# Two transformer layers on eight cores: triangles merged in the first attention, row and column groups in the second, first weights by head

## The chip, the cores and the metric

The kernel runs on the 8 cores of one Trainium2 chip (two dies of four cores). Every core runs the same program on its own data; nothing is sent between cores. The metric is device microseconds of the slowest core. Engines are called PE (TensorE matmul), PEld (its weight loads), DVE (VectorE), ACT (ScalarE), POOL (GpSimd) and SP (SyncE, which issues all DMAs). SBUF is the working memory of 128 partitions, PSUM the 8 accumulator banks of 128 x 512 float32.

## What is computed

Two post-norm layers over x of 4 x 512 tokens x 512 features, cut from the reference:

```python
# attention of layer 0: 32 query heads, 8 key/value heads of 128, rotary, window of 128
q, k = rope((x @ wq).reshape(B,S,32,128)), rope((x @ wk).reshape(B,S,8,128))
allowed = (j <= i) & (j > i - 128)
out0 = softmax(where(allowed, q k^T * 128**-0.5, min)) v @ wo
x = layernorm(x + out0);  x = layernorm(x + ffn0(x))      # ffn: silu(x w1 + b1) * (x w2 + b2) @ w3 + b3
# attention of layer 1: 32 heads of 16, scores / 16 + slope_h * (j - i), causal
q, k, v = split(x @ w_attn + b_attn)
out1 = softmax(where(j <= i, q k^T / 16 + slopes * (j - i), -inf)) v @ w_proj + b_proj
x = layernorm(x + out1);  x = layernorm(x + ffn1(x))
```

## The kernel before

Each pair of cores has one batch entry. Both compute layer 0 for all 512 tokens (4 tiles of 128); from the attention of layer 1 on each core keeps its own 256 tokens (two tiles). Matrix products run in three terms: each operand is split into a rounded high part and the rest, and a product is high x high + high x low + low x high (`three`). So each weight matrix has a cast (L389) and a subtraction (L391) on POOL, each 1024 columns wide per half of a load, except the first two loads (`kv0`, `q0`), which ACT and DVE split. Loads go through the two halves of `stage` in the order of the list `LOADS`.

**Layer 0, attention.** `l0_step(n)` runs for n = 0 to 8; step n does the front of key/value group n (4 query heads) and the back of group n-1. Each engine has the order of its work written out by hand. On PE a step has k, v and four q projections (12 products of 512 columns each), `scores` for four heads (12 products each, of 256 or 128 columns), `transposes` of the probabilities (7 blocks of 128 x 128 a head), the transposes of v, `pv` for four heads (12 products each, shaped as the scores), and `wo_tile` 0 to 3 (12 products of 512 columns each). ACT swaps halves for the rotary embedding (`swap`), rounds high parts (`high`, `pT_high`, `aT_high`) and takes exponentials (`exps`, L1053). DVE does the rotary products (`rotate`, L1294 to L1296), the low parts (L1273), and for each head `mask` (L1317: add the mask, take the minimum of the negated scores, four instructions, mostly 128 x 256), `normalise` (L1328 reciprocal, L1332: four multiplications in SBUF by the reciprocal sums), and `accumulate` (L1365). A score tile of 128 queries has 256 columns: the older block of 128 keys, of which a triangle is allowed, and the block of the queries themselves, of which the other triangle is allowed.

**Layer 1, attention.** 48 units of score tiles of 128 x 512: a unit is two heads for the first own tile (2 x 256 keys) or one head for the second (512 keys). A head has only 16 rows of k, so two heads and three terms are stacked by DMA to 96 rows (`stack`, on SP, 24 transfers a chunk of 8 heads) and one product does all three terms. The loop runs unit by unit: `l1_transposes` (L817, four blocks), `l1_scores` of unit u+3 (L804), `l1_pv` of unit u-2 (L836: the transposed probabilities are the stationary operand, 64 columns of v move, and each product is two instructions). DVE masks (L1515) and copies every other transposed unit (L1525), ACT takes exponentials (L1156) and copies the others. Keys of chunks 2 and 3 and queries of chunks 1 to 3 are projected inside the loop, and the projection, residual and layernorm of the first own tile lie in its last chunk.

Layernorms use `bn_stats` and a Newton root of 12 small linked DVE instructions (L1447 to L1453).

Of the kernel before, what the change touches and what calls it, by code (L numbers as in the profile page):

```python
# [15 lines left out]
P = 128  # L16
# [12 lines left out]
PV = 64  # L29
GR = 4  # L30
# [6 lines left out]
RSQRT_MAGIC = 1597463007.0  # L37
# [11 lines left out]
EARLY = 2  # L49
SLOT = {name: slot for name, slot, _ in LOADS}  # L50


def build(nc, x, xT, weights, b12, b12_rows, battn, bias_rows, rope, mask0, rel, ident, headscale, out):
# [3 lines left out]
    with ctx:  # L57
# [3 lines left out]
        def sem(name):  # L61
# [12 lines left out]
        v1 = sb("v1", [P, TT, HID + PV - D1])  # L74
        pT_hl = sb("pT_hl", [P, 2, 2, 7 * P], f32r)
# [12 lines left out]
        negmax = sb("negmax", [P, 8])  # L88
        sums = sb("sums", [P, 8])
# [14 lines left out]
        probs = probs_all[:, :].rearrange("p (a i k) -> p a i k", i=4, k=256)  # L104
        probs1 = probs_all[:, :].rearrange("p (a k) -> p a k", a=4)
        cos_t, sin_t = tables[:, 0:SEQ], tables[:, SEQ:2 * SEQ]
        mask_t = tables[:, 2 * SEQ:3 * SEQ].rearrange("p (a k) -> p a k", a=2)
        bv_row, q_raw = tables[:, 0:HID], tables[:, HID:HID + OWN]
        work_all = work[:, :, :].rearrange("p a k -> p (a k)")
        pT1 = work_all[:, 0:3 * 512].rearrange("p (a k) -> p a k", a=3)  # L110
# [4 lines left out]
        nat = work_all[:, 3 * 512:3 * 512 + 2 * HID].rearrange("p (a k) -> p a k", a=2)  # L115


        pT_all = pT_hl[:, :, :, :].rearrange("p l b k -> p (l b k)")
        k1 = ((aT_h[:, 0:2, OWN:SEQ], aT_l[:, 0:2, OWN:SEQ]),
              tuple(pT_all[:, a:a + SEQ].rearrange("p (a k) -> p a k", a=2) for a in (2048, 2048 + SEQ)))  # L120
        q1_h, q1_l = aT_h[:, 2:4, OWN:SEQ], aT_l[:, 2:4, OWN:SEQ]
        k_stack = tuple(b[:, :, :, :].rearrange("p l b k -> p (l b) k") for b in (k_hl, q_hl))
        q_stack = (v_hl[:, :, :, :, :].rearrange("p b l (e t) d -> p (b l) e (t d)", e=2),
                   pT_all[:, 0:2048].rearrange("p (r e q) -> p r e q", r=PAIRS, e=2))
# [3 lines left out]
        SC, PJ = bank[0:3], bank[3]  # L128

        s_ident = sem("identity_loaded")  # L130
        s_rope = sem("rotary_and_mask_loaded")
# [9 lines left out]
        s_high0 = sem("first_weights_high_done")  # L141
        s_split = [sem(f"weights_split{i}") for i in range(2)]
# [11 lines left out]
        s_s_free = [sem(f"score_bank_free{i}") for i in range(2)]  # L154
# [9 lines left out]
        s_q = sem("q_ready")  # L164
        s_vT = sem("vT_copied")
        s_v_h = sem("v_high_done")
        s_v = sem("v_ready")
        s_masked = sem("scores_masked")
        s_exp = sem("exp_done")
        s_p = sem("probs_ready")  # L170
# [1629 lines left out]
```

## Time and profile before

| | |
|---|---|
| times of three runs | 631.38 us median (630.77 to 636.83) |
| profiled execution, slowest core (5) | span 631.1 us; no time of its own beside the span is given for it |
| spans of the eight cores | 613.8 to 631.1 us |
| busy PE, PEld | 541.9 us (86%), 476.0 us (75%) |
| busy DVE, ACT, POOL | 482.0 us (76%), 277.6 us (44%), 219.1 us (35%) |
| HBM | 36.38 MB read, 58 GB/s over the span |

The span is the time from the first to the last instruction. A busy PE is not PE at its peak: the duration of a product holds the time in which it drains, so the price of one in a stream is the distance between two starts. Shares of the chain tell which engine's work, or wait, ended last at each step.

### The profile page before, as it was taken

The page shows a single profiled execution, that of the slowest core. Times are in us where ns is not written, and L with a number is a line of the kernel's source. Part 1 is how long each engine was busy: PE and PEld are TensorE (multiplying, and loading weights), DVE is VectorE, ACT ScalarE, POOL GpSimd, SP SyncE. Part 2 cuts the span into 40 slices and gives each one's busy share as a digit, 9 for nine tenths or more (in the row PEclk, how much of TensorE's full clock was granted, in tenths as well). Part 3 has the DMA queues.
Part 4 walks back from the last instruction along what each step waited for, and adds up shares of the span by engine and source line. Part 5 has one row for each costly group of instructions (what it writes and reads, how often), then busy time and mean ns, then how long its engine had stood idle before and what let it go on. Part 6 is the DMA issues. An engine that isn't in the chain of part 4 may idle for free.

```text
span 631.1 us, 9261 instructions; the slowest of 8 cores (613.8 to 631.1 us)
## 1 busy us (share of the span) xinstructions
PE 541.9 (86%) x3184; PEld 476.0 (75%) x3184; DVE 482.0 (76%) x1099; ACT 277.6 (44%) x708; POOL 219.1 (35%) x140
## 2 busy tenths in 40 slices
PE   3955689699599899899699879869899899999994
PEld 2743678588488788788588768758798788999983
DVE  2689878868876888888976886985988664757675
ACT  3423535355265356355355435341122264758410
POOL 0578402620802541641710530453654204440010
PEclk9988879899999899899989989989999898999998
DMA  8643110201202211212120220123031055543000
GB/s 199 179 154 131 40 61 3 99 12 57 84 18 66 68 34 67 68 34 66 68 68 1 68 68 0 34 69 115 1 113 39 19 134 137 143 122 101 2 0 33
DMA packets 19629, 43.79 MB, mean 69 GB/s; under 512 B 3328, under 2 KB 8064, under 8 KB 19456
## 3 DMA queue, kind: packets, MB, share of 16 engines
q1 hardware_dynamic: 19584, 43.21, 22.6%
q8 instruction: 25, 0.41, 0.3%
q14 instruction: 20, 0.16, 0.1%
HBM read 36.38 MB, written 0.52 MB: 58 GB/s over the span
## 4 chain that ended last, share of the span: by engine, by line
DVE 43%; PE 35%; issue 8%; ACT 7%; DMA 3%; SPq 2%; DVEq 1%; ACTq 0%
DVE probs L1332 11%; PE bank L454 8%; PE bank L456 8%; PE bank L455 8%; DVE probs L1317 5%; DVE work L1296 5%; DVE work L1295 4%; PE bank L836 4%; ACT probs L1053 3%; DVE work L1294 3%; DVE pT_hl L1273 3%; SPq L318 2%; PE bank L817 2%; ACT work L1013 2%; DVE xn L1365 2%
## 5 line engine op out<-in xcount | busy, mean ns | idle before, releaser
L1013 ACT ACTIVATE work<-bank 64x512 f32<-64x512 f32 (+1 forms) x112 | 66.4, 593 | 60.3 <-PE bank L456 32.6
L1053 ACT ACTIVATE probs<-probs,negmax 128x256 f32<-128x256 f32 (+1 forms) x128 | 60.5, 475 | 69.7 <-DVE negmax L1317 67.8
L389 POOL CAST wq_h<-stage 128x1024 fp32r<-128x1024 f32 x22 | 27.7, 1261 | 160.8 <-PE bank L456 157.3
L454 PE MATMUL bank<-xT_h,wq_h 128*128 128x512 f32 (+1 forms) x200 | 75.1, 376 | 7.9 <-DVE work L1294 5.6
L1332 DVE TENSOR_SCALAR probs<-probs,recips 128x256 f32<-128x256 f32 (+1 forms) x128 | 73.7, 638 | 1.1
L455 PE MATMUL bank<-xT_l,wq_h 128*128 128x512 f32 (+1 forms) x200 | 73.3, 366 | 0.0
L456 PE MATMUL bank<-xT_h,wq_l 128*128 128x512 f32 (+1 forms) x200 | 73.0, 365 | 0.0
L454 PE MATMUL bank<-wo_h,aT_h 128*128 128x512 f32 x152 | 63.3, 416 | 0.0
L455 PE MATMUL bank<-wo_l,aT_h 128*128 128x512 f32 x152 | 60.8, 400 | 0.0
L456 PE MATMUL bank<-wo_h,aT_l 128*128 128x512 f32 x152 | 60.7, 399 | 0.0
L592 PE MATMUL bank<-ident_t,probs 128*128 128x128 f32 x224 | 35.2, 305 | 29.1 <-DVEq L1349 15.8
L391 POOL TENSOR_TENSOR wo_l<-stage,wo_h 128x1024 fp32r<-128x1024 f32 x24 | 57.8, 2407 | 1.9
L1013 ACT ACTIVATE q_hl<-work 128x512 fp32r<-128x512 f32 x32 | 20.2, 632 | 83.5 <-DVE work L1296 83.5
L391 POOL TENSOR_TENSOR wq_l<-stage,wq_h 128x1024 fp32r<-128x1024 f32 x22 | 55.0, 2501 | 1.8
L1317 DVE CUSTOM_DVE_ANT_0 probs<-bank,tables 128x256 f32<-128x256 f32 (+1 forms) x128 | 44.7, 386 | 12.9 <-DVE negmax L1317 9.9
L592 PEld LDWEIGHTS bank<-ident_t,probs 128*128 128x128 f32 x224 | 29.0, 158 | 33.7 <-issue 32.7
L454 PE MATMUL bank<-pT_hl,v_hl 128*128 128x256 f32 (+1 forms) x128 | 38.0, 297 | 17.2 <-DVE xn L1365 17.2
L454 PEld LDWEIGHTS bank<-xT_h,wq_h 128*128 128x128 f32 x200 | 40.0, 200 | 14.1 <-issue 5.8
L836 PEld LDWEIGHTS bank<-v,work 128*128 128x128 f32 x384 | 49.7, 194 | 1.2
L836 PE MATMUL bank<-v,work 128*128 128x64 f32 x384 | 48.5, 270 | 0.0
L1515 DVE CUSTOM_DVE_ANT_0 probs<-bank,rel_t 128x512 f32<-128x512 f32 (+1 forms) x64 | 33.6, 552 | 18.9 <-issue 13.5
L389 POOL CAST wo_h<-stage 128x1024 fp32r<-128x1024 f32 x24 | 25.7, 1070 | 63.6 <-issue 33.4
(144 smaller groups left out, 1453.2 us busy)
## 6 DMA issues: line engine op xcount, KB each, us to landing
stage<-in_w_q SPq DMA_DIRECT2D x16, 512.0 KB, 4.4
stage<-in_w_o SPq DMA_DIRECT2D x16, 512.0 KB, 3.6
stage<-in_w_kv SPq DMA_DIRECT2D x16, 256.0 KB, 2.9
stage<-in_w_down SPq DMA_DIRECT2D x4, 512.0 KB, 4.0
q_hl<-pT_hl SPq DMA_DIRECT2D x24, 64.0 KB, 2.0
probs<-in_xT SPq DMA_DIRECT2D x4, 256.0 KB, 5.4
xn<-in_x SPq DMA_DIRECT2D x1, 1024.0 KB, 8.7
stage<-in_w_up0a SPq DMA_DIRECT2D x2, 512.0 KB, 3.7
```

What stands on the lines that cost most here:

```text
L389: nc.gpsimd.tensor_copy(w_h[key][:, part], src).then_inc(s_high, 1)
L391: nc.gpsimd.tensor_tensor(w_l[key][:, part], src, word(w_h[key][:, part]), ALU.subtract) \
L454: nc.tensor.matmul(out_ap, ah, bh, start=first, stop=False, skip_group_check=skip)
L455: nc.tensor.matmul(out_ap, ah, bl, start=False, stop=False, skip_group_check=skip)
L456: return nc.tensor.matmul(out_ap, al, bh, start=False, stop=last, skip_group_check=skip)
L592: last = nc.tensor.transpose(T[b][:, k * P:(k + 1) * P], probs[:, h % 2, i, c0:c0 + P], ident_t[:, :])
L836: last = nc.tensor.matmul(O[g % 2][:, to:to + PV], pT1[:, u % 3, at:at + P], v1[:, j, H * D1:H * D1 + PV], start=j == 0, stop=j == keys - 1)
L1013: return nc.scalar.activation(dst, src, ACT.Copy)
L1053: nc.scalar.activation(probs[:, h % 2, i, lo:256], probs[:, h % 2, i, lo:256], ACT.Exp, bias=negmax[:, col:col + 1], scale=-1.0, accum_out ...
L1317: nc.vector.tensor_tensor_reduce(out=probs[:, h % 2, i, lo:256], in0=S[i // 2][:, (i % 2) * 256 + lo:(i % 2) * 256 + 256], in1=mask_t[:, i ...
L1332: last = nc.vector.tensor_scalar(pr, pr, recips[:, c0 + i:c0 + i + 1], None, ALU.mult)
L1515: last = nc.vector.tensor_tensor_reduce(out=probs1[:, u % RING, cols], in0=SC[u % 3][:, cols], in1=rel_t[:, XK:ROW] if which else rel_t[:, ...
```

## The change

1. **Layer 0, scores and softmax.** The mask becomes a merge: the two triangles allowed of a 256-column score tile fill one square of 128 columns (`merge`: a predicated copy for each pair of tiles in PSUM, then one maximum for each pair). Exponentials are taken 128 wide and read PSUM. The scaling by the reciprocal sums moves to ACT (`scale_probs`; DVE keeps the reciprocal, `invert_sums`). Four blocks are transposed a head instead of seven; DVE then multiplies them by the two triangles (`pT_mask`), and the high and low parts are made from that copy. Banks and written orders of all engines change with it.
2. **First loads by head.** The keys' half of `kv0`, x, then the first of four heads of `q0`, tables, the second head. DVE and ACT split the keys' half and two heads, POOL the rest. SP waits for splits before the last two heads and before `kv1`.
3. **POOL** splits all weights in pieces of 256 columns, a cast and a subtraction for each.
4. **Layer 1.** No stacking: each of the three terms is a product of 32 rows, the terms of two units alternating in different row groups. In `l1_pv` v (32 columns, padded with zeros) is the stationary operand and the transposed probabilities move (128 columns), four head pairs in four column groups of one bank. The output is thus transposed already; reciprocals are spread over rows by POOL, transposed by PE and multiplied in. All keys and queries are projected ahead of the loop, which runs by two units. The projection of the first own tile stands behind the last transposes of the loop, its residual and layernorm behind the loop on DVE.
5. **Filling work** on PE: 20 products ahead of the first projection, 24 transposes ahead of the first layernorm's.
6. The Newton root has 2 instructions a step and token tile instead of 3 a step.

```diff
             load_half("kv0", 0)
+            for c in range(HC):
+                load_x(c)
+            load_q0(0)
+            for dst, src in ((cos_t, rope[0]), (sin_t, rope[1])):
+                sp.dma_start(dst, src).then_inc(s_rope, 16)
+            load_q0(1)
             load_half("kv0", 1)
...
+            sp.wait_ge(s_split[0], 1)
+            load_q0(2)
+            sp.wait_ge(s_split[1], 1)
+            load_q0(3)
+
+            sp.wait_ge(s_split[1], 2)
             load("kv1")
...
+                for a in range(part.start, part.stop, 256):
+                    piece, raw = slice(a, a + 256), src[:, a - part.start:a - part.start + 256]
+                    highs[0] += 1
+                    nc.gpsimd.tensor_copy(w_h[key][:, piece], raw).then_inc(s_high, 1)
+                    pool.wait_ge(s_high, highs[0])
+                    last = nc.gpsimd.tensor_tensor(w_l[key][:, piece], raw, word(w_h[key][:, piece]), ALU.subtract)
...
+                def merge(h):
+
+                    if n == h == 0:
+                        dve.wait_ge(s_mask, 16)
+                    for b in range(2):
+                        dve.wait_ge(s_s[b], 4 * n + h + 1)
+                        dve.sem_inc(s_seen["dve"], 1)
+                        nc.vector.copy_predicated(S_pair[b][:, :, 1, :],
+                                                  older_t.bitcast(i32).unsqueeze(1).to_broadcast([P, 2, P]),
+                                                  S_pair[b][:, :, 0, :]).then_inc(s_merged, 1)
+                    for b in range(2):
+                        col = (h % 2) * 4 + 2 * b
+                        dve.wait_ge(s_merged, 8 * n + 2 * h + b + 1)
+                        nc.vector.tensor_reduce(negmax[:, col:col + 2], S_pair[b][:, :, 1, :], mybir.AxisListType.X, ALU.max,
+                                                negate=True).then_inc(s_masked, 1)
...
+                def pT_mask(n, h):
+                    b, use = t_at(n, h)
+                    dve.wait_ge(s_t[b], use + 1)
+                    dve.sem_inc(s_seen["dve"], 1)
+                    blocks = T[b][:, :].rearrange("p (i k) -> p i k", k=P)
+                    raw = pT_raw[:, h % 2]
+                    nc.vector.tensor_tensor(raw[:, :, 0, :], blocks, same_T.unsqueeze(1).to_broadcast([P, TT, P]), ALU.mult)
+                    nc.vector.tensor_tensor(raw[:, 0:TT - 1, 1, :], blocks[:, 1:, :],
+                                            older_T.unsqueeze(1).to_broadcast([P, TT - 1, P]), ALU.mult).then_inc(s_pT_raw, 1)
...
+                def scale_probs(n, h):
+
+                    act.wait_ge(s_recip, 4 * n + h + 1)
+                    c0 = (h % 2) * 4
+                    for i in range(TT):
+                        pr = probs[:, h % 2, i, :]
+                        last = nc.scalar.activation(pr, pr, ACT.Copy, scale=recips[:, c0 + i:c0 + i + 1])
+                    last.then_inc(s_p, 1)
...
+                after(pe, s1_masked, 2 * d - 2)
+                pieces = len(heads_of(2 * d))
+                for i in range(pieces):
+                    for term in range(3):
+                        for u in (2 * d, 2 * d + 1):
+                            H, which, cols = heads_of(u)[i]
+                            rows, own = slice(u % 4 * PR, (u % 4 + 1) * PR), slice(which * P, (which + 1) * P)
+                            low_q = q1_l[H % 2][rows, c, OWN + own.start:OWN + own.stop]
+                            last = nc.tensor.matmul(
+                                SC[u % 4][:, cols], low_q if term == 2 else q1_h[rows, c, H % 2, own],
+                                (k1_l if term == 1 else k1_h)[rows, c, 0:YK if which else XK],
+                                start=term == 0, stop=term == 2)
+                last.then_inc(s1_s, 2)
...
+                for e, j in blocks:
+                    for r in range(PAIRS):
+                        at = (e * 2 + j if kind == 0 else j) * P
+                        v = (c * PAIRS + r) * 3 * D1 + e * D1
+                        last = nc.tensor.matmul(out_ap[r * PR:(r + 1) * PR, own], v_pad[:, j, v:v + PR],
+                                                pT_ring[(4 * n + r) % RING][:, at:at + P],
+                                                start=kind == e == j == 0, stop=(kind != 1) and (e, j) == blocks[-1],
+                                                skip_group_check=True)
...
+            for d in range(DUOS):
+                if d + 2 < DUOS:
+                    l1_scores(d + 2)
+                l1_transposes(2 * d)
+                l1_transposes(2 * d + 1)
+                if d % 2 == 0 and d > 0:
+                    n = d // 2 - 1
+                    l1_pv(n)
+                    if n % 3 == 2:
+                        l1_recip_transposes(n // 3, 0)
+                    if n == QUADS - 3:
+                        l1_recip_transposes(CH - 1, 0)
+            l1_proj(0, range(CH))
+            l1_pv(QUADS - 1)
+            l1_recip_transposes(CH - 1, 1)
+            l1_proj(1, range(CH - 1))
             own_transposes(0)
+            l1_proj(1, (CH - 1,))
```

The new order of a step from n = 2 on:

- PE: k, pv of (n-1, head 1), q0, transposes (n-1, 3), pv (n-1, 2), v, q1, pv (n-1, 3), scores 0, q2, wo 0, scores 1, wo 1, transposes 0, q3, transposes of v, scores 2, wo 2, transposes 1, wo 3, scores 3, pv (n, 0), transposes 2
- ACT, from the first exponentials: exps 0, swap 3, scale 0, high 3, exps 1, swap 4, pT_high 0, v_high, scale 1, exps 2, high 4, scale 2, pT_high 1, exps 3, aT_high 0, pT_high 2
- DVE, from the first merge: merge 0, aT_low (n-1, 3), rot_low 2, invert 0, rotate 3, merge 1, accumulate 0, pT_mask 0, rot_low 3, pT_low 0, invert 1, accumulate 1, merge 2, v_low, rotate 4, invert 2, rot_low 4, accumulate 2, pT_mask 1, accumulate 3, merge 3, pT_mask 2, pT_low 1

## Rows read from the trace of the kernel before

**Rows 1.** The page, chain that ended last, by line.

```profile
DVE probs L1332 11%; PE bank L454 8%; PE bank L456 8%; PE bank L455 8%; DVE probs L1317 5%; DVE work L1296 5%; DVE work L1295 4%; PE bank L836 4%; ACT probs L1053 3%; DVE work L1294 3%; DVE pT_hl L1273 3%; SPq L318 2%; PE bank L817 2%; ACT work L1013 2%; DVE xn L1365 2%
```

**Rows 2.** Windows by stage: us, busy by engine (instructions), granted clock, DMA, GB/s.

```profile
17.30:97.20 79.90, 57.98 (x270) 49.47 (x271) 64.14 (x109) 32.51 (x80) 41.69 (x28) 0.87 0.35 108
...
147.90:198.60 50.70, 44.18 (x249) 38.67 (x249) 40.65 (x89) 23.99 (x62) 18.67 (x12) 0.97 0.16 53
198.60:245.30 46.70, 44.49 (x251) 38.35 (x250) 39.50 (x90) 23.95 (x62) 18.88 (x12) 0.96 0.17 57
...
393.20:436.50 43.30, 34.79 (x191) 30.25 (x190) 33.26 (x70) 16.15 (x43) 21.30 (x12) 0.88 0.24 80
436.50:515.00 78.50, 71.83 (x452) 65.12 (x451) 61.71 (x144) 19.38 (x45) 28.58 (x18) 0.96 0.17 48
515.00:600.00 85.00, 83.20 (x669) 79.02 (x667) 55.30 (x176) 54.15 (x154) 20.30 (x12) 0.98 0.39 106
```

**Rows 3.** Timelines of POOL and DVE: start, us, engine, instruction, count.

```profile
38.18 2.37 POOL L391 TENSOR_TENSOR wo_l<-stage,wo_h 128x1024 fp32r<-128x1024 f32 x1
...
44.67 1.28 POOL L391 TENSOR_TENSOR wkv_l<-stage,wkv_h 128x512 fp32r<-128x512 f32 x1
...
38.30 6.43 DVE L1332 TENSOR_SCALAR probs<-probs,recips 128x128 f32<-128x128 f32 x4
...
321.28 1.08 DVE L1332 TENSOR_SCALAR probs<-probs,recips 128x128 f32<-128x128 f32 x4
```

**Rows 4.** Waits of PE, whole span: us in total, times, longest.

```profile
PE bank L454 <- DVE xn L1365: 17.2, 4, 4.3
```

**Rows 5.** Timeline of PE in the ninth step, idle time in brackets.

```profile
426.27 1.73 PE L592 MATMUL bank<-ident_t,probs 128*128 128x128 f32 x7 [5.47 <-DVE pT_hl L1273]
```

**Rows 6.** Timeline of PE in a steady step.

```profile
292.35 0.22 PE L454 MATMUL bank<-k_hl,q_hl 128*128 128x128 f32 x1
...
293.76 0.93 PE L592 MATMUL bank<-ident_t,probs 128*128 128x128 f32 x7
294.44 0.48 PE L454 MATMUL bank<-wo_h,aT_h 128*128 128x512 f32 x1
...
297.28 0.39 PE L454 MATMUL bank<-xT_h,wq_h 128*128 128x512 f32 x1
```

**Rows 7.** Groups by shape, 147.9 to 393.2 us: count, busy us, mean ns.

```profile
L1332 DVE TENSOR_SCALAR probs<-probs,recips 128x256 f32<-128x256 f32 x60 | 29.9, 555 | 0.0
L1317 DVE CUSTOM_DVE_ANT_0 probs<-bank,tables 128x256 f32<-128x256 f32 x60 | 23.7, 421 | 6.3 <-DVE negmax L1317 6.3
L1273 DVE TENSOR_TENSOR q_hl<-work,q_hl 128x512 fp32r<-128x512 f32 x20 | 19.5, 975 | 2.9
L1273 DVE TENSOR_TENSOR pT_hl<-bank,pT_hl 128x512 fp32r<-128x512 f32 x20 | 13.7, 686 | 1.5
```

**Rows 8.** Timeline of PE in the loop of layer 1.

```profile
507.56 0.64 PE L804 MATMUL bank<-k_hl,v_hl 96*128 96x512 f32 x3
...
586.15 0.61 PE L817 MATMUL bank<-ident_t,probs 128*128 128x128 f32 x4
586.51 0.48 PE L804 MATMUL bank<-q_hl,pT_hl 96*128 96x512 f32 x1
586.83 1.00 PE L836 MATMUL bank<-v,work 128*128 128x64 f32 x8
587.67 0.61 PE L817 MATMUL bank<-ident_t,probs 128*128 128x128 f32 x4
...
597.68 0.61 PE L817 MATMUL bank<-ident_t,probs 128*128 128x128 f32 x4
```

**Rows 9.** Groups by shape, 500 to 631 us.

```profile
L1515 DVE CUSTOM_DVE_ANT_0 probs<-bank,rel_t 128x512 f32<-128x512 f32 x32 | 21.8, 685 | 10.3 <-PE bank L804 5.3 <-issue 4.9
```

**Rows 10.** Timelines of PE and DVE: first query projection, first mask of step 1.

```profile
17.30 0.80 PE L454 MATMUL bank<-xT_h,wq_h 128*128 128x512 f32 x1 [2.24 <-DVE wq_l L1273]
...
94.44 0.28 DVE L1317 CUSTOM_DVE_ANT_0 probs<-bank,tables 128x128 f32<-128x128 f32 x1
```

More of the change, by code:

```diff
@@ L1069, in aT_high @@
                     copy(aT_h[:, h, :], O[h % 2][:, :]).then_inc(s_aT_h, 1)
-                if front and n != 1:
+                if not back:
+                    swap(0, 0)
+                    first_queries_high(1)
+                    swap(0, 1)
+                    high(0, 0)
+                    swap(0, 2)
+                    high(0, 1)
+                    high(0, 2)
+                    exps(0)
+                    swap(0, 3)
+                    exps(1)
+                    swap(0, 4)
+                    scale_probs(0, 0)
+                    high(0, 3)
+                    v_copy()
+                    pT_high(0, 0)
+                    scale_probs(0, 1)
+                    v_high()
+                    high(0, 4)
+                    exps(2)
+                    swap(1, 0)
+                    pT_high(0, 1)
+                    scale_probs(0, 2)
+                    exps(3)
+                    aT_high(0, 0)
+                    high(1, 0)
+                    pT_high(0, 2)
+                    return
@@ new lines, in l0_step @@
+                if not front:
+                    return
+                high(n, 2)
+                exps(0)
+                swap(n, 3)
+                scale_probs(n, 0)
+                high(n, 3)
+                exps(1)
+                swap(n, 4)
+                pT_high(n, 0)
+                v_high()
+                scale_probs(n, 1)
+                exps(2)
+                high(n, 4)
+                scale_probs(n, 2)
+                pT_high(n, 1)
+                exps(3)
+                aT_high(n, 0)
@@ L1109, in ffn_tanh @@
+                pT_high(n, 2)
             def ffn_tanh(f, m):
@@ new lines, in l0_step @@
+                rotate(n, 2)
+                merge(0)
+                aT_low(n1, 3)
+                rot_low(n, 2)
+                invert_sums(n, 0)
+                rotate(n, 3)
+                merge(1)
+                accumulate(0)
+                pT_mask(n, 0)
+                rot_low(n, 3)
+                pT_low(n, 0)
+                invert_sums(n, 1)
+                accumulate(1)
+                merge(2)
+                v_low()
+                rotate(n, 4)
+                invert_sums(n, 2)
@@ L1428, in ln_tile_stats @@
+                rot_low(n, 4)
+                accumulate(2)
+                pT_mask(n, 1)
+                accumulate(3)
+                merge(3)
+                pT_mask(n, 2)
+                pT_low(n, 1)
             def ln_tile_stats(k, t):
```

1088 lines of the change are left out of this document (538 added, 550 removed).

## The prediction

> **What bounds the kernel now.** I read the chain of waits by line first, then the windows by stage, then the timelines of the engines in one step, last the groups by shape for prices. The chain is led by one line that computes almost nothing: L1332, the scaling of probabilities on DVE, with 11% of the span [rows 1]. The windows cut the run into a start (17.3 to 97.2 us), six full steps of layer 0 (97.2 to 393.2: four of 50.7 and two of 46.7 us, one of each shown), its end, the feed-forward stage with the projections of layer 1, the loop of layer 1, and the tail [rows 2]. Three stages have three limits.
>
> In the start DVE is busy 64.14 of 79.90 us and POOL 41.69; in a full step they are busy 40.65 and 18.67 of 50.70, and PE 44.18 [rows 2]. The timelines show why DVE is slow where POOL works: four multiplications by reciprocals take 1.08 us when POOL is idle and 6.43 when POOL subtracts 1024 columns for 2.37 us at a time [rows 3]. PE waits behind that: four waits of up to 4.3 us each before a `pv` [rows 4] and 5.47 us in the ninth step [rows 5]. So layer 0 is bound by DVE held up by POOL, with PE close behind.
>
> The loop of layer 1 is another thing: PE is busy 83.20 of 85.00 us, DVE only 55.30 and ACT 54.15 [rows 2]. A unit takes 1.52 us on PE from start to start: four transposes 0.36, the scores 0.32, `pv` 0.84 [rows 8].
>
> **Part by part.** Everything is set against the profiled execution, span 631.1 us. The median of the runs is 631.38, so what lies around the span is below half a microsecond and I carry none. Gains are negative.
>
> *Start, -22.* From the first query product at 17.30 to the first mask of step 1 at 94.44 [rows 10] are 77.1 us. (a) The first query product waits for a split of the whole first query load; that load is 1 MB behind 1.5 MB, and a head of it is a quarter. By its share of the 17.3 us it is ready 3 to 5 us earlier: -4, bounds 0 and -6 (0 if x, not the weights, arrives last). SP now waits for splits before the last two heads and before `kv1`, and `kv1`, `ident`, `q1`, x and all later loads are queued behind those waits; POOL's splits and through them `k(1)` and `q(1, 0)` wait for that. I cost it at nothing, since these projections stand after some 20 us of other work on PE; without that cover it costs the two loads' flight, some 5 us. (b) Four scalings between 1.08 and 6.43 [rows 3] go from DVE, mean of the ends 3.75, so 15.0; `pT_mask` comes, 0.69 for 512 columns out of PSUM [rows 7] and some 0.55 for 384, 4 x 1.24 = 5.0: -10. (c) DVE's other instructions that read only SBUF (two in each rotation, the low parts) mean 0.98 for 512 columns against 0.69 for those out of PSUM [rows 7]; in the start, with POOL busy half the time, some 16 of them lose about 0.5 each with POOL's 1024-column pieces: -8, bounds 0 and -12. A subtraction of 512 columns takes 1.28, of 1024 2.37 [rows 3], so one of 256 some 0.73.
>
> That a whole POOL instruction is waited for is what 6.43 beside 2.37 suggests. The Trainium skill, "SBUF — State Buffer", section "Who interferes with whom", says so outright: DVE and GpSimd share a pair of ports under an exclusive lock, held for the instruction, and the loser blocks. If the two shared bandwidth instead, cutting the pieces would give nothing and (c) would go: the sum would be 8 us higher. The trace agrees with the lock as far as rows 3 go.
>
> *Full steps, -26.* PE's floor: ten projections at 2.84, eight times 1.41 for scores and `pv` (same shapes), four times 0.68 for seven transposes and 0.39 for four of v [rows 6]: 42.8 us; with four blocks a head instead of seven 41.6. DVE: 40.65 [rows 2], less the scalings (29.9 us for 60 of 80 in 4.8 steps, with the narrower fourth 2.0 a head [rows 7]: 8.0), plus `pT_mask` 4.9, plus `pT_low`, which becomes one instruction of 896 columns out of SBUF (by the row of 0.98 for 512 [rows 7] 0.5 more a head, 1.9; below, nothing): 39.5, and some 2 less for shorter waits behind POOL, 37.5. No row shows a predicated copy. Merge against mask is four instructions of 256 columns each way, 0.42 each [rows 7]: nothing; if the copy takes two passes, 3.4 a step; if the maxima without accumulator reads are cheaper, -1. I take nothing, for the shape is that of the row. ACT takes 16 scalings of 128 columns; even at 0.42 each that is 6.7 on top of 24.0 [rows 2], and its exponentials become narrower: no bound, but it stands in the written order.
>
> Neither floor is reached, because of that order. q3 ends 30.5 us after the step's start (eight projections, five times 1.41, two transposes). Behind it on ACT stand `swap 4` and only then `pT_high 0`, together 2.4, and `pT_low 0` and all of DVE's list after it wait for them. That list is 13.9 us by the prices above, 15 with short waits for POOL, and ends with `pT_low 1`, which `pv(n, 1)` needs 2.84 after the next step's start: 30.5 + 2.4 + 15 - 2.84 = 45. So the step is 45 us, bounds 41.6 and 49. Four times 5.7 and twice 1.7: -26, bounds -46 and -2.
>
> *End of layer 0, -6.* PE's 5.47 us before the last transposes [rows 5] is a scaling under POOL's splits; ACT's scaling and `pT_mask` leave about 1.5 of it: -4. The window's granted clock is 0.87 to 0.88 here and in the start, 0.96 to 0.98 elsewhere [rows 2]; the fall follows the waits and I take -2 for their going. Bounds -2 and -9.
>
> *Feed-forward and projections, -2.* PE is busy 71.83 of 78.50 [rows 2], so no more than 6.7 can go. The fill of 24 transposes and the shorter root touch only that gap. Bounds -6 and +2 (two instructions a tile instead of three for two tiles are more instructions, each of which may wait for POOL).
>
> *Loop of layer 1, -18.* From the first scores to the last transposes 507.56 to 597.68, 90.1 us [rows 8]. Two units together now cost PE: transposes 0.72; scores six products, at 2.84 / 12 = 0.24 each 1.42 one after the other, 0.71 if the two row groups overlap; `pv` 16 instructions, at 0.105 [rows 8] 1.68 in turn, 0.42 if the four column groups overlap. Sum 3.82 or 1.85, against 3.04 now. No row shows products in groups of rows or columns. DVE: two masks at 0.69 [rows 9] and 1.17 copies at 0.69, 2.2. I take overlap, since halfway between the ends, 2.8, is still close to DVE's own figure, and add 0.4 for hand-overs: 2.6, times 24 is 62.4. Keys of chunks 2 and 3 and three query chunks lie before the loop now but cost PE the same: 2 x 2.84 + 3 x 1.41 = 9.9. 72.3 against 90.1: -18. Bounds: 2.2 a pair (-27) and 3.82 (+12). POOL's new work there (spreading reciprocals, parts of the output) has 12 us a chunk to hide in.
>
> The Trainium skill, "TensorEngine Tiling (Array Packing)", section "Key Properties", speaks against this part: changing the tiling mode, not only the tile, drains the engine. Scores, transposes and `pv` are three modes. No run here shows a drain; the duration of a product beyond its distance, 0.39 against 0.24, would be one: 0.15. With 2.5 changes a pair PE would be at 2.2 and the sum some 5 us higher.
>
> *Tail, +2.* The first own tile's projection (2.84 [rows 6]) stands ahead of the last `pv`, and its layernorm on DVE ahead of the other tile's output, where both were inside the loop: +3; shorter roots give 1 back. Bounds 0 and +4.
>
> Sum: -22 - 26 - 6 - 2 - 18 + 2 = -72, so 559 us.
>
> **Rivals.** (1) *Hand-overs, not the port, make the step*: `scores` to `merge`, `exps`, `invert`, `scale`, `transposes`, `pT_mask`, `pT_high`, `pT_low`, `pv` now change engine eight times a head where mask and scaling were on one. Then a step stays at 49: -14, -2, -3, -2, -18, +2, sum -37, 594 us. For it: a step of 46.7 exists already, with DVE busy 39.50. Against: two heads are in flight. (2) *The groups don't overlap*: 24 x 3.82 + 9.9 = 101.6, +12 instead of -18, 589 us; PE would be the bound again. (3) *Both floors are reached*: steps of 41.6, pairs of 2.2, -46 and -27: 529 us. Against: the written order above. (4) *Slower: POOL becomes the bound.* A step has 20 pieces, 40 instructions where it had 10 to 12. By the 0.73 above and half of it for a cast the pieces take 22 us. If each instruction now waits for a DVE instruction that holds the port, 0.8 us, 32 more: 55 us a step, 8 steps 10 us over mine, 639 us. It delays from 0.56 us of wait an instruction and is slower than before from some 0.78. Against: a subtraction of 512 took 1.28 beside a working DVE [rows 3], little over half of 2.37.
>
> **How the numbers follow.** Forecast (559) 0.65; hand-overs (594) 0.10; no overlap (589) 0.08; floors (529) 0.12; POOL (639) 0.05. The bounds of steps, start and loop, taken two at a time, give 532 to 600, which takes in rivals 1 and 2 and leaves out 3 and 4, 0.17. A measurement of this kernel tells about 1% from no change. All but POOL lie over 1% faster: 0.93 with 0.02 for a sum of several ends near zero, and 0.05 slower.
>
> **What would show it.** L1332's successor must be gone from DVE and the chain shared by PE and DVE; a step's window 45 us with DVE busy near 38 and POOL near 22; waits of PE at most 2 to 3 us, before scores 3 or `pv(n, 1)`; the first merge of step 1 near 72 us; in the loop 2.6 us a pair with DVE over 80% busy and the four products of a column group starting within one product's time. Starts 0.1 us or more apart, one after the other, would show rival 2; POOL busy without gaps rival 4; gaps on both PE and DVE in a step rival 1.

## The result and the profile after

The changed kernel takes 550.6 us (median of 4 runs, 549.5 to 551.2) beside 631.2 of the kernel before: a ratio of 0.871, 95% interval [0.867, 0.876]. The forecast was 559. The profiled execution spans 548.4 us on core 2, 82.7 less than before; my terms gave 72. In some executions pairs of cores run for 140 to 160 us of layer 0 at a granted clock of 0.81, with the same program as the others (cores 0 and 1 in the profile of e1, cores 6 and 7 in that of e5), so the times below are medians of the executions that this lengthens least; in e6 and e7 it stands in all of them, and the loop of layer 1 is read there on the cores whose clock is 1.00.

The chain of waits of after, by engine and by line, answers to [rows 1]:

```profile
PE 71%; DVE 15%; ACT 8%; issue 3%; DMA 2%; SPq 0%; DVEq 0%; ACTq 0%
PE bank L522 19%; PE bank L524 18%; PE bank L523 18%; PE bank L891 4%; PE bank L877 3%; ACT work L1080 3%; PE bank L917 2%; DMA stage<-in_w_q 2%; PE bank L676 2%; ACT pT_hl L1080 2%; DVE work L1427 1%; DVE work L1426 1%; DVE q_hl L1399 1%; ACT q_hl L1080 1%; DVE work L1424 1%
```

DVE led it before with a line that computed almost nothing; now three lines of matrix products lead it (L522 to L524, the three terms). The windows by stage, cut at the first query product, at the first merge (L1447) of steps 1, 2 and 3, of steps 5 and 6, and at the first scores and the last transposes of the loop of layer 1, with columns as in [rows 2]:

```profile
15.32:69.23 53.91, 47.71 (x242) 40.42 (x243) 41.21 (x70) 31.77 (x83) 42.38 (x60) 0.88 0.39 115
69.23:114.50 45.27, 43.26 (x239) 37.37 (x238) 35.95 (x61) 26.95 (x74) 40.95 (x61) 0.96 0.29 93
114.50:158.08 43.58, 41.50 (x237) 35.48 (x236) 36.56 (x62) 26.85 (x74) 39.15 (x57) 1.00 0.23 75
244.63:287.83 43.20, 41.41 (x237) 35.38 (x236) 34.49 (x61) 26.86 (x74) 22.70 (x33) 1.00 0.20 64
439.24:511.26 72.02, 69.66 (x796) 53.09 (x796) 56.71 (x174) 55.82 (x163) 24.68 (x46) 0.98 0.11 34
511.26:548.40 37.14, 26.74 (x153) 20.84 (x153) 24.45 (x73) 5.68 (x16) 2.59 (x2) 0.93 0.04 15
```

DVE fell from 40.65 us a step to 34.5 to 36.6, the four waits before a `pv` of [rows 4] are gone, and PE, at 41.5 of 43.5, is now the fullest engine. By stage, the profiled executions (core 5 of before, core 2 of after):

| stage | before | after | change | predicted |
|---|---|---|---|---|
| to the first mask or merge of step 1 | 94.4 | 69.2 | -25.2 | -22 |
| six steps (to that of step 7) | 296.1 | 262.0 | -34.1 | -26 |
| end of layer 0, feed-forward, projections | 117.1 | 108.0 | -9.1 | -8 |
| loop of layer 1 | 90.1 | 72.0 | -18.1 | -18 |
| tail | 33.4 | 37.1 | +3.7 | +2 |

Core 5 of before, on which I read all terms, was slow in the start: the other seven cores reach the first mask of step 1 at 82.9 to 88.9 us, the cores of after reach the first merge at 66.4 to 69.4. On the medians of the eight cores the start gives 18.1 us, the six steps 33.2, the next stage 7.9, the loop 19.4, and the tail costs 3.8.

What is left of a step beyond PE's 41.5 is read in the timelines of ACT, DVE and PE in step 4 (start, duration, line; the bracket is the idle time before it and what ended it):

```profile
213.12 1.20 ACT L1080 ACTIVATE work<-bank 64x512 f32<-64x512 f32 x2 [3.03 <-PE bank L524]
214.34 0.95 ACT L1080 ACTIVATE pT_hl<-ring 128x896 fp32r<-128x896 f32 x1
```

```profile
211.07 0.55 DVE L1468 TENSOR_TENSOR ring<-bank,tables 128x384 f32<-128x384 f32 x1
...
215.33 1.28 DVE L1399 TENSOR_TENSOR pT_hl<-ring,pT_hl 128x896 fp32r<-128x896 f32 x1 [3.11 <-ACT pT_hl L1080]
...
222.05 0.78 DVE L1399 TENSOR_TENSOR q_hl<-work,q_hl 128x512 fp32r<-128x512 f32 x1 [0.37 <-ACT q_hl L1080]
...
227.61 1.41 DVE L1399 TENSOR_TENSOR pT_hl<-ring,pT_hl 128x896 fp32r<-128x896 f32 x1
```

```profile
222.88 0.33 PE L522 MATMUL bank<-k_hl,q_hl 128*128 128x128 f32 x1 [1.40 <-DVE q_hl L1399]
```

ACT does `swap` 4 the moment the fourth query is there, then `pT_high` 0, whose input has lain ready since DVE's triangles ended at 211.6. DVE stands 3.11 us for it. PE pays before scores 3 (`q_hl`), by its waits over the whole span (total, times, longest):

```profile
PE bank L522 <- DVE q_hl L1399: 12.9, 8, 2.7
PE bank L676 <- ACT probs L1136: 6.0, 8, 3.0
```

### The profile page after: what moved, and what is told of

The parts are those of the page before. It is cut to its first block, busy times and chain, and to the rows that moved or that the text cites. A ratio compares the mean times of both kernels' runs of the same rounds, so it can differ in the third digit from the quotient of the medians.

```text
span 548.4 us, 9632 instructions; the slowest of 8 cores (542.1 to 548.4 us)
## 1 busy us (share of the span) xinstructions
PE 507.4 (93%) x3304; PEld 429.0 (78%) x3304; DVE 419.6 (77%) x879; ACT 297.4 (54%) x803; POOL 327.0 (60%) x490
## 4 chain that ended last, share of the span: by engine, by line
PE 71%; DVE 15%; ACT 8%; issue 3%; DMA 2%; SPq 0%; DVEq 0%; ACTq 0%
PE bank L522 19%; PE bank L524 18%; PE bank L523 18%; PE bank L891 4%; PE bank L877 3%; ACT work L1080 3%; PE bank L917 2%; DMA stage<-in_w_q 2%; PE bank L676 2%; ACT pT_hl L1080 2%; DVE work L1427 1%; DVE work L1426 1%; DVE q_hl L1399 1%; ACT q_hl L1080 1%; DVE work L1424 1%
## 5 line engine op out<-in xcount | busy, mean ns | idle before, releaser
L428 POOL CAST wq_h<-stage 128x256 fp32r<-128x256 f32 x92 | 48.9, 532 | 82.9 <-PE bank L524 72.3
L1080 ACT ACTIVATE work<-bank 64x512 f32<-64x512 f32 (+3 forms) x105 | 60.7, 579 | 48.1 <-PE bank L524 38.7
L430 POOL TENSOR_TENSOR wo_l<-stage,wo_h 128x256 fp32r<-128x256 f32 x96 | 78.6, 818 | 7.7
L430 POOL TENSOR_TENSOR wq_l<-stage,wq_h 128x256 fp32r<-128x256 f32 x92 | 76.6, 833 | 7.4
L522 PE MATMUL bank<-xT_h,wq_h 128*128 128x512 f32 (+1 forms) x200 | 73.8, 369 | 0.8 <-DVE wq_l L1399 0.8
L524 PE MATMUL bank<-xT_h,wq_l 128*128 128x512 f32 (+1 forms) x200 | 71.9, 359 | 0.0
L522 PE MATMUL bank<-wo_h,aT_h 128*128 128x512 f32 x152 | 61.5, 404 | 0.4 <-DVE aT_l L1399 0.4
L428 POOL CAST wo_h<-stage 128x256 fp32r<-128x256 f32 x96 | 57.1, 595 | 6.9 <-PE bank L524 6.9
L524 PE MATMUL bank<-wo_h,aT_l 128*128 128x512 f32 x152 | 60.0, 395 | 0.0
L1399 DVE TENSOR_TENSOR pT_hl<-ring,pT_hl 128x896 fp32r<-128x896 f32 x32 | 40.9, 1279 | 24.7 <-ACT pT_hl L1080 22.7
L1126 ACT ACTIVATE probs<-bank,negmax 128x128 f32<-128x128 f32 x128 | 45.2, 365 | 18.3 <-DVE negmax L1453 18.3
L522 PE MATMUL bank<-k_hl,q_hl 128*128 128x256 f32 (+1 forms) x128 | 37.8, 295 | 12.9 <-DVE q_hl L1399 12.9
L1136 ACT ACTIVATE probs<-probs,recips 128x128 f32<-128x128 f32 x128 | 40.9, 390 | 8.8 <-DVE recips L1459 8.4
L522 PEld LDWEIGHTS bank<-xT_h,wq_h 128*128 128x128 f32 x200 | 39.0, 195 | 6.3 <-DVE wq_l L1399 1.5
L524 PEld LDWEIGHTS bank<-xT_h,wq_l 128*128 128x128 f32 x200 | 38.8, 194 | 5.8
L523 PEld LDWEIGHTS bank<-xT_l,wq_h 128*128 128x128 f32 x200 | 39.1, 195 | 4.7
L430 POOL TENSOR_TENSOR wkv_l<-stage,wkv_h 128x256 fp32r<-128x256 f32 x46 | 39.0, 847 | 3.7
L522 PE MATMUL bank<-pT_hl,v_hl 128*128 128x256 f32 (+1 forms) x128 | 37.3, 291 | 3.8 <-DVE pT_hl L1399 3.8
```

The lines of the kernel that those rows point to most:

```text
L428: nc.gpsimd.tensor_copy(w_h[key][:, piece], raw).then_inc(s_high, 1)
L430: last = nc.gpsimd.tensor_tensor(w_l[key][:, piece], raw, word(w_h[key][:, piece]), ALU.subtract)
L522: nc.tensor.matmul(out_ap, ah, bh, start=first, stop=False, skip_group_check=skip)
L523: nc.tensor.matmul(out_ap, ah, bl, start=False, stop=False, skip_group_check=skip)
L524: return nc.tensor.matmul(out_ap, al, bh, start=False, stop=last, skip_group_check=skip)
L1080: return nc.scalar.activation(dst, src, ACT.Copy)
```

## The experiments

Labels e1 to e12. "Step 1" is the first merge or mask of step 1, "six steps" the time from there to that of step 7, both of the profiled core (e1: core 6). The diffs are cut to the lines that matter.

| kernel | us | ratio to before [95%] | step 1 | six steps |
|---|---|---|---|---|
| before | 631.2 | 1 | 94.4 | 296.1 |
| after | 550.6 | 0.871 [0.867, 0.876] | 69.2 | 262.0 |
| e1 pieces wide again | 581.7 | 0.922 [0.919, 0.925] | 80.8 | 273.1 |
| e2 before, pieces of 256 | 582.0 | 0.925 [0.921, 0.929] | 76.3 | 273.2 |
| e3 scaling back on DVE | 580.3 | 0.920 [0.918, 0.923] | 72.8 | 286.3 |
| e4 high part ahead of swap | 531.8 | 0.843 [0.841, 0.845] | 69.1 | 246.6 |
| e5 scores unit by unit | 549.1 | 0.869 [0.858, 0.879] | | |
| e6 pv group by group | 578.8 | 0.916 [0.904, 0.927] | | |
| e7 more changes of tiling | 573.6 | 0.908 [0.899, 0.918] | | |
| e8 e2 and scaling on ACT | 577.9 | 0.913 [0.903, 0.922] | 75.5 | 269.2 |
| e9 no fill | 551.1 | 0.875 [0.871, 0.880] | 70.6 | 261.6 |
| e10 e4 and more fill | 533.0 | 0.845 [0.842, 0.849] | 71.0 | 246.9 |
| e11 e10 and order of step 0 | 532.7 | 0.844 [0.840, 0.848] | 70.3 | 247.3 |
| e12 e4 and pieces of 128 | 567.8 | 0.899 [0.894, 0.904] | 73.0 | 248.9 |

**e1 and e2: the pieces taken away, and alone.**

```diff
-for a in range(part.start, part.stop, 256):
+size = min(1024, part.stop - part.start)           # e1, in after; e2 puts the loop by 256 into before
+for a in range(part.start, part.stop, size):
```

> The changed kernel with GpSimd's splits in whole pieces again (1024 columns for a query or output half, 512 for the others) instead of 256. If a GpSimd instruction is waited for whole by DVE, as the prediction holds, DVE's instructions that touch only SBUF lose again what the short pieces gave: the start some 8 us longer, and 1 to 2 us in each of the steps in which GpSimd is busy more than half the time (the first three or four of seven): 10 to 16 us more, 560 to 567 us, with DVE's low parts and rotations near 1 us or above in the start. If the two only share bandwidth, or if PE now covers all of it, within 2 us of 550.6.

> The kernel before with only GpSimd's splits cut into pieces of 256. If DVE's scalings there are slow because each waits for a whole GpSimd instruction, the four scalings of a head fall from up to 6.4 us to 2 to 3.5, the steps of 50.7 us come near the 46.7 that two steps already have, and the start gives 8 to 15: 20 to 35 us less, 596 to 611 us. If the hand-over between the two engines costs per instruction and not by its length, four times as many of them give nothing or cost time: 625 to 645 us.

e1 came out at 581.7 (expected 560 to 567), e2 at 582.0 (expected 596 to 611): the pieces are worth 31 us in the new kernel and 49 in the old one. A rotation's last sum on DVE and the subtraction on POOL beside it, in e1 (core 0):

```profile
69.46 2.77 DVE L1428 TENSOR_TENSOR work<-work 128x512 f32<-128x512 f32 x1
```

```profile
68.96 2.72 POOL L431 TENSOR_TENSOR wq_l<-stage,wq_h 128x1024 fp32r<-128x1024 f32 x1
```

and the same instruction of after beside a cast on POOL, then where it waits longest:

```profile
62.74 0.77 DVE L1427 TENSOR_TENSOR work<-work 128x512 f32<-128x512 f32 x1
...
119.78 1.11 DVE L1427 TENSOR_TENSOR work<-work 128x512 f32<-128x512 f32 x1
```

It takes 0.69 alone. In e1 POOL's instruction had 2.22 us still to run when it began, and it took 2.22 + 0.55; at 119.78 POOL's subtraction of 256 columns (119.21, 1.13 us) had 0.56 to run, and it took 0.56 + 0.55. The sum, the rest of POOL's instruction plus 0.54 to 0.55, holds for all 6 such meetings in this profile of e1 and all 26 in after's. The Trainium skill, "SBUF — State Buffer", section "Who interferes with whom", has a DVE instruction with two SBUF inputs contend with a GpSimd instruction that reads SBUF, and calls the shared ports an exclusive lock; the trace agrees: the whole rest of POOL's instruction is waited out.

Where the 31 us of e1 lie (medians of its cores 2 to 7 against those of after): 77.0 us to step 1 against 67.9; 274.7 for the six steps against 261.5; 112.2 from step 7's merge to layer 1's first scores against 106.9; 75.0 in the loop of layer 1 against 71.1. A step of core 4:

```profile
254.27:299.74 45.47, 41.65 (x238) 35.57 (x237) 35.91 (x62) 26.93 (x74) 14.84 (x8) 1.00 0.17 57
```

The start costs 9 us where I expected 8, and a step the 2 us that I had put down for waits behind POOL (45.5 against 43.4). But I expected that of three or four steps, not of all six, and nothing of the stages behind them, which cost 9 more.

**e3 and e8: the place of the scaling.** e3 puts one multiplication of 512 columns a head behind DVE's reciprocal, in after; e8 puts four multiplications a head on ACT, in e2.

```diff
+pr = probs[:, h % 2, :, :]                                        # e3, DVE, in invert_sums
+nc.vector.tensor_tensor(pr, pr, recips[:, c0:c0 + 4].unsqueeze(2).to_broadcast([P, TT, P]), ALU.mult)
+nc.scalar.activation(pr, pr, ACT.Copy, scale=recips[:, c0 + i:c0 + i + 1])   # e8, ACT, for each tile i
```

> The changed kernel with the scaling of the probabilities back on DVE, one instruction of 512 columns a head behind the reciprocal, ScalarE's four of 128 gone. By the prediction DVE's list behind the high part of head 0 sets the step, so one such instruction in that list (some 1.0 us) lengthens each step by about 1 us, and the start by 2 to 4: 557 to 564 us. If what counts is the number of changes of engine, one less a head, 543 to 550 us. If PE covers all of it, within 2 us of 550.6.

> The kernel before with GpSimd's pieces of 256 and the scaling of probabilities on ScalarE, but without the triangles in one square and with layer 1 as it was. Pieces alone gave 583.2 us and steps of 45.4. If the scaling's place is what the rest of layer 0 gains, DVE loses 8 us of work a step, the step comes to 43 to 44, and the time is 562 to 570 us (18 of the distance to 550.6 being the loop of layer 1). If the triangles are what makes it pay (narrower exponentials and scalings on ScalarE, seven blocks of transposes as four), steps stay at 45 or grow, 575 to 590 us.

e3 costs 30 us, not 7 to 13, so PE does not cover it and one hop of engines less does not pay. One step of e3 (core 2) and a stretch within it, then a step of e2 (core 2) and of e8 (core 3):

```profile
163.28:210.93 47.65, 43.92 (x237) 38.16 (x236) 38.39 (x65) 22.20 (x58) 28.35 (x41) 0.93 0.17 56
185.70:192.50 6.80, 5.69 (x27) 5.69 (x28) 4.74 (x10) 2.73 (x10) 6.32 (x12) 0.50 0.22 77
```

```profile
186.81 0.47 PE L522 MATMUL bank<-k_hl,q_hl 128*128 128x128 f32 x1 [3.73 <-DVE q_hl L1393]
```

```profile
169.16:214.54 45.38, 42.61 (x249) 37.11 (x248) 37.72 (x91) 23.92 (x61) 24.58 (x40) 1.00 0.19 60
```

```profile
162.40:207.45 45.05, 43.16 (x250) 36.92 (x249) 31.61 (x75) 30.06 (x77) 24.31 (x40) 1.00 0.17 59
```

In e3 PE's waits before scores (`q_hl`) grew from 12.9 to 29.3 us: DVE's list behind `pT_high` 0 became longer, as the prediction's chain has it, but by four times what I expected. Two scalings, not one, stand in it ahead of scores 3 (0.69 and 1.25 us), so the wait there is 3.73 us instead of 1.40. In that wait the granted clock falls to 0.50 (1.2 instead of 2.4 GHz) for 6.8 us, and PE's busy time rises from 41.5 to 43.9 us for the same 237 products: the wait costs 2.3 us and its clock 2.4. Beside e2, which also scales on DVE (in four instructions a head, e3 in one), e3's six steps are 13 us longer: the triangles in one square, with their masking of transposed blocks and their written orders, are a loss while DVE scales. In e8 DVE falls to 31.6 us and the step moves only 0.3, to the 45 of the second outcome that I had written down. PE is busy 43.16 of that step's 45.05, and by [rows 6] seven blocks a head allow no less than 42.8; the rest is four waits, the longest for a scaling on ACT:

```profile
167.80 0.98 PE L598 MATMUL bank<-ident_t,probs 128*128 128x128 f32 x7 [0.81 <-ACT probs L1069]
```

From e8 to after (triangles, with their banks and orders) six steps fall by another 7.2. So the two edits pay together: scaling alone 4 us on six steps, triangles alone a loss of 13, both 11.

**e4: the prediction's chain, cut.**

```diff
                 exps(1)
+                pT_high(n, 0)
                 swap(n, 4)
-                pT_high(n, 0)
                 v_high()
```

> The changed kernel with two steps of ScalarE's written order exchanged: the high part of head 0's transposed probabilities ahead of the swap of the fourth query, in steps 1 to 7. In the trace of after DVE stands 3.1 us before the low part of head 0, and ScalarE stands 3.0 us before that swap although the high part's input is there. If the prediction's chain (fourth query, swap, high part, DVE's list, scores 3) is what a step pays beyond PE's 41.6, the list starts 2.6 us earlier, the waits before scores 3 and the transposes of head 1 (1.4 and 0.4 us) go, a step falls from 43.4 to 41.7, and the time is 536 to 541 us. If another wait stands right behind (the first pv of the next step, or PE's own gaps), 546 to 551 us.

531.8 us, 3.4% less than after, below the 536 to 541 expected, and the fastest kernel of the study. A step of it on core 0:

```profile
192.30:233.40 41.10, 41.10 (x238) 35.64 (x237) 34.54 (x61) 26.71 (x74) 28.49 (x40) 1.00 0.25 64
```

```profile
202.87 0.95 ACT L1080 ACTIVATE pT_hl<-ring 128x896 fp32r<-128x896 f32 x1 [1.75 <-DVE ring L1468]
204.34 1.20 ACT L1080 ACTIVATE work<-bank 64x512 f32<-64x512 f32 x2 [0.52 <-PE bank L524]
```

The swap still waits for PE, so it lost nothing; DVE's `pT_low` 0 no longer waits 3.11 but 0.42 us; PE has no wait left in the steps and is busy 41.10 of 41.10. That is rival 3's floor for the steps, reached by an exchange of two lines. It gave 2.3 us a step where I expected 1.7, 15.4 on the six steps, and 3.2 more between step 7 and layer 1.

**e5, e6 and e7: groups and changes of tiling in layer 1.**

```diff
-for term in range(3):
-    for u in (2 * d, 2 * d + 1):                                  # scores
+for u in (2 * d, 2 * d + 1):                                      # e5
+    for term in range(3):
-for e, j in blocks:
-    for r in range(PAIRS):                                        # pv
+for r in range(PAIRS):                                            # e6
+    for e, j in blocks:
+l1_scores(d + 2, 0); l1_transposes(2 * d); l1_scores(d + 2, 1); l1_transposes(2 * d + 1)   # e7, in one line
```

> The changed kernel with the products of layer 1's scores in another order: the three terms of one unit one after the other, then the three of the other, so that the two row groups no longer alternate. If neighbours in different row groups overlap (in the trace of after the second of a pair starts with the first, and pairs are 0.23 us apart), a pair of units costs three more starts of 0.23 us: 0.7 on 2.43, times 24 is 17 us: 564 to 570 us, the loop from 72 to 88 us. If the overlap comes from something else than the order (the weight loads, say), within 2 us of 550.6.

> The changed kernel with layer 1's pv products ordered by column group: the four blocks of one group one after the other, then the next group. If only neighbours in different column groups overlap, a quad's 32 product rows at 0.11 us take 3.5 us instead of 1.0: 2.5 on a quad, times 12 is 30 us: 572 to 584 us. If a product needs its group only while its own columns run, so that order does not matter, within 2 us of 550.6.

> The changed kernel with each pair's scores of layer 1 cut in two, the second part between the pair's two sets of transposes: the same products, two more changes between kinds of tiling for each of 22 pairs. By the prediction's 0.15 us a change 6.6 us more, by the 0.1 us that the starts in the trace of after show 4.4: 554 to 558 us. If a change costs nothing of itself, 549 to 552 us. If the later scores make DVE's masks late instead, more than 560 us, with PE waiting for DVE or ScalarE in the loop.

From the first scores to the last transposes the loop takes 70.8 to 71.1 us in after on the five cores whose clock is 1.00 there, 71.2 to 71.3 in e5 (seven cores), 84.9 in e6 (seven) and 79.9 to 80.0 in e7 (three). e5 is the second outcome that I had written down, in a form that I had not thought of. The program of e5 has the three terms of one unit, then those of the other (`k_hl`, `q_hl`, `aT_l`, `k_hl`, `q_hl`, `aT_l`); its timeline on core 4 has them in pairs still, the second unit's first product starting with the first unit's:

```profile
456.22 0.50 PE L877 MATMUL bank<-k_hl,v_hl 32*128 32x512 f32 x2
456.56 0.40 PE L877 MATMUL bank<-q_hl,v_hl 32*128 32x512 f32 x2
456.79 0.40 PE L877 MATMUL bank<-k_hl,aT_l 32*128 32x512 f32 x2
```

e6 lies between its two outcomes: a quad's `pv` takes 2.39 us (466.47 to 468.86 on core 7) instead of 1.01, not 3.5. So products of two column groups that stand eight instructions apart overlap in part. e7's timeline on core 5:

```profile
470.56 0.50 PE L880 MATMUL bank<-k_hl,v_hl 32*128 32x512 f32 x2
470.99 0.66 PE L895 MATMUL bank<-ident_t,probs 128*128 128x128 f32 x4
471.58 0.49 PE L880 MATMUL bank<-q_hl,v_hl 32*128 32x512 f32 x2
471.92 0.39 PE L880 MATMUL bank<-k_hl,aT_l 32*128 32x512 f32 x2
472.24 0.66 PE L895 MATMUL bank<-ident_t,probs 128*128 128x128 f32 x4
472.82 0.38 PE L880 MATMUL bank<-k_hl,v_hl 32*128 32x256 f32 x2
```

From 470.56 to 472.82 are 2.26 us for what takes 1.91 in one piece (467.85 to 469.76 in after): two more changes, 0.17 each. PE's busy time in the loop grew by 7.5 us for 44 changes, 0.17 each, and its waits by 1.4. The price that the prediction named, 0.15, holds, for changes between products of 32 rows and transposes of 128. The Trainium skill, "TensorEngine Tiling (Array Packing)", section "Key Properties", says that a change of mode drains the engine, without a figure; the trace agrees, with 0.17 us.

**e9, e10 and e11: filling and the order of the start.** e9 sets both fills to zero. e10 is e4 with ten products of 512 columns before the third chunk of x and ten before the first scores. e11 adds to e10:

```diff
+invert_sums(0, 3)        # DVE: now right behind pT_mask(0, 2)
+scale_probs(n1, 3)       # ACT, step 1: now ahead of swap(1, 1)
```

> The changed kernel without the filling products at the start and without the 24 filling transposes before layer 0's layernorm is read. In the trace of after TensorE's granted clock is 1.00 behind the first fill, but falls to 0.50 from 11 us on, when the first key's products wait 2.6 us for x, so the first fill warms only six products that wait anyway. If that is so and the second fill touches only the gap that the prediction named, 550 to 552 us. If the fills are what shortened the start and the end of layer 0, 555 to 562 us.

> The kernel with the high part ahead of the swap (531.8 us) and ten filling products of 512 columns in each of two waits of the start: before the third chunk of x, and before the first scores. If the low clock behind those waits (0.43 us a product of 512 columns in place of 0.23, some 22 products from 11.6 us on and 8 from 28) delays what waits for those products, the first merge of step 1 comes 2 to 4 us earlier: 528 to 530 us. If the loads and the rotation behind them decide alone, 531 to 533 us.

> The kernel with those two fills, and step 0's last head brought forward: the reciprocals of head 3 right behind the mask of head 2 on DVE, its scaling ahead of the swap of the next query on ScalarE. In the trace TensorE stands 3.0 us there and the clock falls behind it. If that wait falls to about 1.5 us, 1.5 to 2.5 us less than with the fills alone. If the pv of head 2 then waits instead, no difference.

None moves the time by as much as its interval (e9 against after, e10 and e11 against e4). In e11 the wait of 3.0 us fell to 1.7, and a new one of 1.2 us, for a rotation, stood right behind it. In e10 the first fill began at the low clock and kept PE from the third chunk of x, whose split had ended at 12.5 us:

```profile
11.22 0.79 PE L522 MATMUL bank<-xT_h,wkv_h 128*128 128x512 f32 x1 [1.76 <-DVE xT_l L1406]
12.66 3.15 PE L613 MATMUL bank<-xT_h,wkv_h 128*128 128x512 f32 x10
```

The products behind it are faster (a granted clock of 1.00 from 14 us on, where after has 0.50 until 21), and then wait 2.0 us for the second head's weights: the loads decide.

**e12: smaller pieces.** e4 with 128 instead of 256 in the loop of e1's diff.

> The kernel with the high part ahead of the swap (531.8 us) with GpSimd's pieces of 128 columns instead of 256. If DVE waits for whole GpSimd instructions, its longest waits are halved again, which steps that PE bounds at 41.2 no longer show, and the start may give 1 to 2 us: 529 to 532 us. If each of twice as many GpSimd instructions waits for DVE, GpSimd falls behind in the first steps, where it is busy 41 of 45 us, PE waits for weights, and the time is 535 to 550 us.

36 us slower than e4, beyond the 535 to 550 of its second outcome, and not in the steps, which are 40.8 to 40.9 through step 3 and 42.5 at most behind it (core 3). POOL's 958 instructions are busy 423 us instead of 331; it falls behind and makes PE wait between step 7 and layer 1 (116.0 us against 104.8 in e4), and more in the loop, where its spreading of reciprocals (L508) is queued behind the splits of the last feed-forward weights. Its step, and PE's longest wait, on core 3:

```profile
154.70:195.60 40.90, 40.90 (x238) 35.67 (x237) 34.40 (x61) 26.75 (x74) 36.83 (x79) 1.00 0.21 66
```

```profile
PE bank L927 <- POOL tables L508: 17.4, 1, 17.4
```

On that core the loop takes 96 us instead of 71.1, on all cores over 91. This is rival 4, in another place than I had it.

## Why the prediction was right, and where its terms were off

**What bounds the kernel: right, and larger than I made it.** DVE held up by POOL was the bound; e2 shows it by taking nothing else. My terms for shorter pieces were -8 in the start and 2 us a step, 20 in all; alone they give 49 (44 on the medians of the cores: 10 to step 1, 23 in the six steps, and 11 behind them, where I had put nothing). The steps of that reasoning that failed are the sizes of (c) and of a step's "some 2 less": I credited the place of the scaling with most of the gain and the pieces with the rest, where the two remove partly the same loss. The first mask or merge of step 7 comes at 381.7 us in before, 348.4 in e2, 352.3 in e1 and 329.0 in after (medians of the cores, of e1's cores 2 to 7): 33 for the pieces alone, 29 for all the rest, 53 for both. A sum of single edits would have counted some 10 us twice; mine did not because it was made for the end state.

**Start, -22 against -25.2.** On the medians of the cores it is -18.1, so part of the agreement is that of one core. The first query product came 2.0 us earlier (15.32 against [rows 10]), not 4, inside the bounds; PE stood 2.6 us for x's third chunk and ran at a granted clock of 0.50 from 11 to 21 us behind it. SP's waits before the last loads cost nothing on the profiled core, where PE never waits for POOL. No run takes the loads by head alone; what they gave is not shown apart.

**Full steps, 45 against 43.7 on the mean.** The chain is right up to DVE's list (q3, `swap` 4, `pT_high` 0) and e4 shows it: cutting it at the second link takes the step to PE's floor of 41.1, where I had 41.6. The last link was off: my sum ran to `pv(n, 1)`, but PE waits earlier, 1.4 us before scores 3 for a low part in the middle of the same list, and `pv(n, 1)` starts at 229.07, 0.05 us after its input. The list from `pT_low` 0 to the end of `pT_low` 1 took 13.7 us (215.33 to 229.02), just under my 13.9 to 15. The copy and the maximum of a merge cost 0.42 and 0.41 for 256 columns, as the mask did [rows 7]. My price for POOL was too low: 0.86 and 0.56 us for a subtraction and a cast of 256 beside DVE where I had 0.73 and half of it, so a step has 22 to 41 us of POOL instead of 22.

**End of layer 0, feed-forward, projections: -9.1 against -8.** PE's waits there fall from 14.0 to 6.1 us; the 5.47 of [rows 5] is gone, and 2.65 stand before a `pv` instead. The fills, costed at nothing, are worth nothing (e9). No run takes the shorter root away.

**Loop, -18.1 against -18: the number right by luck, a reason wrong.** I had DVE at 2.2 us a pair as the bound and 0.4 for hand-overs. PE is the bound, busy 69.66 of 72.02 us, DVE 79% where I asked for over 80. PE's pair is 2.43 us, not 1.85 with overlap: by the timeline of after eight transposes 1.02 instead of 0.72, scores 0.90 instead of 0.71, half a quad's `pv` 0.50 instead of 0.42. Two and a half changes of tiling at 0.17 are 0.42 of the difference of 0.58. So the 0.4 that I added to DVE's 2.2 for hand-overs stood in for the changes of tiling that I had written down one paragraph further and left out of the sum.

```profile
466.83 1.09 PE L891 MATMUL bank<-ident_t,ring 128*128 128x128 f32 x8
467.85 0.50 PE L877 MATMUL bank<-k_hl,v_hl 32*128 32x512 f32 x2
468.19 0.39 PE L877 MATMUL bank<-q_hl,v_hl 32*128 32x512 f32 x2
468.42 0.39 PE L877 MATMUL bank<-k_hl,aT_h 32*128 32x512 f32 x2
468.74 1.09 PE L891 MATMUL bank<-ident_t,probs 128*128 128x128 f32 x8
```

Two row groups start together (x2, 0.23 us from pair to pair at the end), and a quad's 32 `pv` products take 1.01 us, not 3.5, so rival 2 is out.

**Tail, +3.7 against +2.** PE waits 2.0 us for the layernorm of the first own tile (L1619), which was inside the loop before. It lies inside my bounds of 0 to +4.

**Rivals.** Hand-overs (1): a step of 49 did not come. Floors (3): not in after, but in e4, so the forecast's reason against it, the written order, was the right one. POOL (4): not at 256 columns, and at 128 through layer 1. What stays open is how the start's gain divides between the loads by head, the scaling and the triangles.

## What to carry to other kernels

Where the bound engine waits out whole instructions of another, cut those into pieces before moving anything off the bound engine, and stop where the pieces' own price makes it late for a consumer far downstream. When a step's chain passes an engine that waits for one input while the next entry of its list is ready, exchange the two entries first: here that was worth a quarter of the whole change. Price an edit in the list in which it will stand; moving the scaling off DVE was worth 4 us on six steps in the old list and 24 in the new one.

## What the runs showed of the hardware

- A wait of PE can cost twice. In e3 the wait of 3.73 us in each step brings 6.8 us at a granted clock of 0.50, and PE's busy time is 43.9 instead of 41.5 us for the same 237 products; behind after's wait of 1.40 us the clock stays at 1.00.
- A DVE sum with both inputs in SBUF waits out the rest of POOL's running instruction and then takes 0.55 us (32 of 32 meetings in e1 and after).
- Products in two row groups run side by side even when the program has three of one ahead of those of the other (e5); in four column groups with eight instructions of one ahead of the next they overlap in part (e6: 2.39 us a quad between 1.01 and 3.5).
- A change between products of 32 rows and transposes of 128 costs 0.17 us on PE (e7).
- POOL's price per column beside a working DVE rises as the pieces shrink: subtractions of 1024, 256 and 128 columns took 2.51, 0.86 and 0.56 us in layer 0 (of the query weights in e1, after and e12), which for 1024 columns is 2.5, 3.4 and 4.5.
